# Layer 2's experts in one space of 40 tiles, their results gathered chunk by chunk behind the loop

## The diff under test

Layer 2's two choices share one list of tiles: an expert's slots hold first the tokens that have it as choice 0, then those that have it as choice 1. The list has 2 x 16 + 8 = 40 tiles. The token lists of both choices are accumulated in one bank and read once. All 32 gathers of results are issued behind the last store, 8 for each chunk (4 of either choice). The vector engine adds in the same order. Layers 0 and 3 keep their 24 tiles. The diff, cut to its core:

```diff
-SET = NB + E
-TILES = {l: k * SET for l, k in CHOICES.items()}
+TILES = {l: k * NB + E for l, k in CHOICES.items()}
+MOST = max(TILES.values())
...
-        sorted_y = {(l, k): nc.dram_tensor(f"sorted_y_{l}_{k}", (SET * P, P), F32, kind="Internal").ap() for l, k in sets}
+        sorted_y = {l: nc.dram_tensor(f"sorted_y_{l}", (n * P, P), F32, kind="Internal").ap() for l, n in TILES.items()}
...
+            if last:
+                v.wait_ge(done, k + 1)
+                found = ps[inverse_bank][:, 0:2 * n].rearrange("p (m t) -> p m t", m=2)
...
+                ch.link(v.tensor_copy(token_of[:, 0:n], tokens))
...
+                ins = pe.matmul(ps[inverse_bank][:, 0:2 * n], in_row[:, b, :],
+                                in_tile(n)[:, b].rearrange("p m t -> p (m t)"),
+                                start=(k == 0 and b == 0), stop=(last and b == NB - 1))
...
+            if choices == 2:
+                ch.link(v.tensor_tensor(count, n[:, 0:E], n[:, E:2 * E], ALU.add))
+            else:
+                ch.link(v.tensor_copy(count, n))
...
             for k in range(choices):
                 w = pos[:, :, k * E:(k + 1) * E]
-                ch.link(v.tensor_tensor(w, w, over(first_row[:, k, :], NB), ALU.add))
+                if k:
+                    ch.link(v.tensor_tensor(first_row, first_row, n[:, 0:E], ALU.add))
+                ch.link(v.tensor_tensor(w, w, over(first_row, NB), ALU.add))
...
                     def fetch_back(k, b):
-                        if b == 0:
-                            g.wait_ge(s_st[k], 16 * (SET // GROUP))
...
                     for j in range(nt):
                         fetch(j)
-                        if choices == 2 and j >= nt - NB:
-                            fetch_back(0, j - (nt - NB))
-                    for b in range(NB):
-                        if layer == 0 and b == NB // 2:
-                            norm_c.gpsimd(g)
-                        if layer == 2 and b in (10, 14):
-                            norm_x.power(g, (b - 10) // 4)
-                        fetch_back(choices - 1, b)
+                    g.wait_ge(s_st, 16 * (nt // GROUP))
+                    for c in range(NC):
+                        for k in range(choices):
+                            for b in range(c * TPC, (c + 1) * TPC):
+                                if layer == 0 and b == NB // 2:
+                                    norm_c.gpsimd(g)
+                                if layer == 2 and k == 1 and c >= 2 and b % TPC == 2:
+                                    norm_x.power(g, c - 2)
+                                fetch_back(k, b)
...
-                    for k in range(choices):
-                        for c in range(NC):
+                    for c in range(NC):
+                        for k in range(choices):
                             v.wait_ge(s_back[k][c], 16 * TPC)
```

More of the change, by code:

```diff
@@ L67, in constants @@
     c["own_row"] = rows[:, None].astype(np.float32)
-    c["tiles"] = np.broadcast_to(np.arange(SET, dtype=np.float32), (P, SET)).copy()
+    c["tiles"] = np.broadcast_to(np.arange(MOST, dtype=np.float32), (P, MOST)).copy()
     c["cosT"] = np.tile(cos.T, (2, 1)).copy()
@@ L77 @@
          ("idx", (E,)), ("rbias", (E,)), ("bo1", (P,)), ("router", (3, E)),
-         ("tiles", (SET,)), ("iota", (P,)), ("own_row", (1,)))
+         ("tiles", (MOST,)), ("iota", (P,)), ("own_row", (1,)))
 class Chain:
@@ L158, in build @@
         slots = sb("slots", [P, 2 * NB], I32)
-        tile_expert = sb("tile_expert", [P, max(TILES.values()) + 3], I32)
+        tile_expert = sb("tile_expert", [P, MOST + 3], I32)
         tiles_row, iota, own_row = view["tiles"], view["iota"], view["own_row"]
-        token_of = sb("token_of", [P, max(TILES.values())], I32)
-        sets = [(l, k) for l in CHOICES for k in range(CHOICES[l])]
-        sorted_y = {(l, k): nc.dram_tensor(f"sorted_y_{l}_{k}", (SET * P, P), F32, kind="Internal").ap() for l, k in sets}
+        token_of = sb("token_of", [P, MOST], I32)
+        sorted_y = {l: nc.dram_tensor(f"sorted_y_{l}", (n * P, P), F32, kind="Internal").ap() for l, n in TILES.items()}
         token_rows = {l: nc.dram_tensor(f"token_rows_{l}", (T, P), F32, kind="Internal").ap() for l in CHOICES}
@@ L1079, in build, with in_tile, invert @@
         in_row = kv[:, 0:1024].bitcast(BF16).rearrange("p (b r) -> p b r", b=NB)
-        in_tile = kv[:, 1024:1024 + NB * SET].bitcast(BF16).rearrange("p (b m t) -> p b m t", b=NB, m=2)
         inverse_bank = 3
-        def invert(v, ch, k, slot_of, seen, done):
-            tile, row = kv[:, 1408:1408 + NB], kv[:, 1424:1424 + NB]
+        def in_tile(n):
+            return kv[:, 1024:1024 + NB * n].bitcast(BF16).rearrange("p (b m t) -> p b m t", b=NB, m=2)
+        def invert(v, ch, n, k, last, slot_of, seen, done):
+            tile, row = kv[:, 1664:1664 + NB], kv[:, 1680:1680 + NB]
+            one_hot = in_tile(n)
             ch.link(v.tensor_scalar(tile, slot_of, 1.0 / P, 0.5 / P - 0.5, ALU.mult, ALU.add))
@@ L1091, in invert, with find_tokens @@
                 v.wait_ge(done, k)
[L1092 to L1095, removed]
+            here = kv[:, 1696:1696 + NB * n].rearrange("p (b t) -> p b t", b=NB)
+            ch.link(v.tensor_tensor(here, over(tiles_row[:, 0:n], NB), bc(tile, n), ALU.is_equal))
+            ch.add(v.tensor_tensor(one_hot[:, :, 0, :], here, bc(iota[:, 0:NB], n), ALU.mult))
+            ch.link(v.tensor_scalar(one_hot[:, :, 1, :], here, own_row, None, ALU.mult))
             for c in range(NC):
                 v.tensor_tensor(part(in_row, c), over(iota, TPC), chunk_row(row, c), ALU.is_equal).then_inc(seen, 1)
[L1098 to L1104, removed]
+            if last:
+                v.wait_ge(done, k + 1)
+                found = ps[inverse_bank][:, 0:2 * n].rearrange("p (m t) -> p m t", m=2)
+                tokens = kv[:, 1696:1696 + n]
+                ch.link(v.tensor_copy(tokens, found[:, 1, :]))
+                ch.link(v.scalar_tensor_tensor(out=tokens, in0=found[:, 0, :], scalar=float(P), in1=tokens,
+                                               op0=ALU.mult, op1=ALU.add))
+                ch.link(v.tensor_copy(token_of[:, 0:n], tokens))
         def chunk_row(row, c):
             return bc(row[:, c * TPC:(c + 1) * TPC], P)
-        def find_tokens(pe, k, seen, done):
+        def find_tokens(pe, n, k, last, seen, done):
             for b in range(NB):
@@ L1113, in find_tokens @@
                     pe.wait_ge(seen, NC * k + b // TPC + 1)
-                ins = pe.matmul(ps[inverse_bank][:, 0:2 * SET], in_row[:, b, :],
-                                in_tile[:, b].rearrange("p m t -> p (m t)"), start=(b == 0), stop=(b == NB - 1))
+                ins = pe.matmul(ps[inverse_bank][:, 0:2 * n], in_row[:, b, :],
+                                in_tile(n)[:, b].rearrange("p m t -> p (m t)"),
+                                start=(k == 0 and b == 0), stop=(last and b == NB - 1))
             ins.then_inc(done, 1)
@@ L1124, in place @@
             pads = [work[:, at:at + 24 * kk].rearrange("p (b k) -> p b k", k=kk) for at in (1280, 1664)]
[L1126 to L1130, removed]
+            tiles = [tiny[:, at:at + 12] for at in (0, 24)]
+            count, first_row = tiny[:, 48:48 + E], stat[:, 11, 0:E]
+            nt = choices * NB + E
+            numbers, packed = work[:, 0:nt + 6], work[:, 128:128 + nt + 3]
             ch.add(v.memset(tiny[:, 0:48], 0.0))
@@ L1143, in place @@
             ch.link(v.tensor_tensor(pos, pos, within, ALU.add))
-            ch.link(v.tensor_copy(count, by_choice(n)))
+            if choices == 2:
+                ch.link(v.tensor_tensor(count, n[:, 0:E], n[:, E:2 * E], ALU.add))
+            else:
+                ch.link(v.tensor_copy(count, n))
             ch.link(v.tensor_scalar(count, count, 1.0 / P, (P - 1.0) / P - 0.5 + 0.5 / P, ALU.mult, ALU.add))
@@ L1148, in place @@
             ch.link(v.tensor_scalar(count, count, ROUND, None, ALU.subtract))
-            ch.link(v.tensor_copy(tiles[0][:, :, 4:12], count))
+            ch.link(v.tensor_copy(tiles[0][:, 4:12], count))
             for i, step in enumerate((1, 2, 4)):
                 p0, p1 = tiles[i % 2], tiles[1 - i % 2]
-                ch.link(v.tensor_tensor(p1[:, :, 4:12], p0[:, :, 4:12], p0[:, :, 4 - step:12 - step], ALU.add))
-            end = tiles[1][:, :, 4:12]
+                ch.link(v.tensor_tensor(p1[:, 4:12], p0[:, 4:12], p0[:, 4 - step:12 - step], ALU.add))
+            end = tiles[1][:, 4:12]
             ch.link(v.tensor_tensor(first_row, end, count, ALU.subtract))
@@ L1161, in place @@
                 ch.link(v.tensor_copy(slots[:, k * NB:(k + 1) * NB], stat[:, 10, :]))
[L1162 to L1172, removed]
+                invert(v, ch, nt, k, k == choices - 1, stat[:, 10, :], seen, found)
+            ended = work[:, 256:256 + nt * E].rearrange("p (t e) -> p t e", e=E)
+            ch.link(v.tensor_tensor(ended, bc(tiles_row[:, 0:nt], E), over(end, nt), ALU.is_ge))
```

(21 more changed lines are left out.)

## The program it belongs to

```python
scores = jax.nn.softmax(xf @ Wg.T, axis=-1)
expert_weights, expert_indices = jax.lax.top_k(scores, K)          # K = 2 of E = 8
expert_weights = expert_weights / expert_weights.sum(-1, keepdims=True)
gates = (jax.nn.one_hot(expert_indices, E, dtype=xf.dtype) * expert_weights[..., None]).sum(axis=1)
h1 = _lora_in(xf, W1, b1, A1, B1)          # 128 -> 256, per expert
h3 = _lora_in(xf, W3, b3, A3, B3)
g = jax.nn.silu(h1) * h3
y_e = _lora_out(g, W2, b2, A2, B2)         # 256 -> 128, per expert
y = jnp.einsum('te,ted->td', gates, y_e)
```

## Baseline

| what | value |
|---|---|
| median of 3 runs | 1392.43 us |
| the profiled execution's own time | 1394.79 us |
| its span in the profile | 1392.8 us |
| tensor engine (PE) busy | 1010.3 us, 73% |
| vector engine (DVE) busy | 828.3 us, 59% |
| scalar engine (ACT) busy | 580.2 us, 42% |
| GpSimd (POOL) busy | 540.5 us, 39% |
| fetches by indirect DMA, all layers (line 1421) | 96, 980 ns each on POOL |
| gathers back into `kv` (line 1429; choice 1 of layer 2 goes to `kT`) | 48, 950 ns each on POOL |

### One profiled run, no edit

One profiled execution on the slowest core, in us unless ns is written; L12 is line 12 of the kernel. 1 busy time (PEld: TensorE's weight loads), 2 busy tenths in 40 slices (PEclk: granted clock), 3 DMA queues, 4 the chain that ended last, 5 costly groups with the idle time before them and its releaser, 6 DMA issues. The chain is left out here.

```text
span 1392.8 us, 24079 instructions
## 1 busy us (share of the span) xinstructions
PE 1010.3 (73%) x8470; PEld 716.8 (51%) x8470; DVE 828.3 (59%) x1681; ACT 580.2 (42%) x1665; POOL 540.5 (39%) x515
## 2 busy tenths in 40 slices
PE   4896597159999955655994499716965999994491
PEld 3564354047777743543664255403644777763250
DVE  3676534755555595694775555554765666655632
ACT  3354134135555533133552255413543666671160
POOL 3342123633333464022431146553425666651344
PEclk9798599569999956875996589956986999995595
DMA  9100112300000010000001123310000000000122
GB/s 326 42 2 13 38 27 59 112 8 1 2 1 2 1 18 0 11 30 1 1 3 31 70 55 80 71 30 1 2 2 1 2 2 2 2 2 0 46 61 75
DMA packets 37747, 42.89 MB, mean 31 GB/s; under 512 B 3608, under 2 KB 31648, under 8 KB 36816
## 3 DMA queue, kind: packets, MB, share of 16 engines
q1 hardware_dynamic: 32368, 29.37, 6.8%
q0 software_dynamic: 5120, 10.50, 3.5%
q10 hardware_dynamic: 144, 1.50, 0.3%
HBM read 30.86 MB, written 10.49 MB: 30 GB/s over the span
## 5 line engine op out<-in xcount | busy, mean ns | idle before, releaser
L1421 POOL DMA_INDIRECT oT_s<-token_rows,token_of x96 | 94.1, 980 | 206.6 <-POOLq L1191 111.8
L747 DVE TENSOR_REDUCE kv<-bank 128x8 f32<-128x1024 f32 x96 | 117.0, 1224 | 68.4 <-PE bank L647 68.4
L818 ACT ACTIVATE work<-bank 128x1024 f32<-128x1024 f32 x96 | 98.2, 1023 | 134.7 <-PE bank L656 134.7
L647 PE MATMUL bank<-kv,qT 32*128 32x512 f32 x384 | 114.2, 725 | 16.2 <-POOL kv L619 16.2
L303 PE MATMUL bank<-small,xn 128*128 128x128 f32 x144 | 33.9, 411 | 120.6 <-DVE xn L261 72.0
L2035 POOL TENSOR_TENSOR work<-work,tiny 128x512 f32<-128x512 f32 x64 | 66.4, 1040 | 124.5 <-DVE tiny L1941 124.4
L627 POOL TENSOR_TENSOR kv<-kv,small 128x512 f32<-128x512 f32 x48 | 50.0, 1042 | 153.9 <-DVE kv L755 153.9
L288 POOL TENSOR_TENSOR stat<-stat 128x4 f32<-128x4 f32 x52 | 52.7, 1034 | 143.4 <-DVE stat L254 137.9
L2498 ACT ACTIVATE work<-bank,tiny 128x128 f32<-128x128 f32 x256 | 91.7, 424 | 15.3 <-DVE tiny L2436 15.3
L303 PEld LDWEIGHTS bank<-small,xn 128*128 128x128 f32 x144 | 27.0, 217 | 125.7 <-issue 43.3
L656 PE MATMUL bank<-kv 32*128 32x256 f32 x512 | 77.4, 420 | 0.5 <-ACT work L818 0.5
(11 more groups left out here) (368 smaller groups left out, 2783.5 us busy)
## 6 DMA issues: line engine op xcount, KB each, us to landing
sorted_y<-kv SPq DMA_DIRECT2D x24, 256.0 KB, 2.5
token_rows<-work SPq DMA_DIRECT2D x2, 1024.0 KB, 5.1
arena_a<-in_l_w_dram SPq DMA_DIRECT2D x2, 1024.0 KB, 7.7
work<-in_l_rows_dram SPq DMA_DIRECT2D x1, 2048.0 KB, 9.0
oT_s<-token_rows,token_of POOLq DMA_INDIRECT x96, 2.8
small<-in_small_dram ACTq DMA_DIRECT2D x1, 1460.0 KB, 6.8
two_T<-in_ctxT_dram SPq DMA_DIRECT2D x1, 1024.0 KB, 11.7
arena_a<-in_l_gate_dram SPq DMA_DIRECT2D x1, 1024.0 KB, 9.1
```

Source lines behind the costliest of these rows:

```text
L647: ins = pe.matmul(ps[g], qT[rows(g), blk(b)], km[b % 2][rows(g), :], start=True, stop=True)
L747: v.tensor_reduce(at, banks[:, 2 * h:2 * h + 2, :].rearrange("p g (j k) -> p g j k", j=4), AX_X, ALU.max, negate=True).then_inc(s_mx, 1)
L818: s.activation(prob[b % 2][:, h * 1024:(h + 1) * 1024], banks[:, 4:6, :].rearrange("p g k -> p (g k)"), ACT.Exp, scale=scale)\
L1421: g.indirect_dma_start(tile_in[:, j % GROUP, :], None, token_rows[layer], bass.IndirectOffsetOnAxis(ap=token_of[:, j:j + 1], axis=0))\
```

## Timing with the edit

The kernel needs nearly the same time, 0.22% less.

| kernel | median | ratio to the kernel before, 95% interval |
|---|---|---|
| before | 1393.04 us (20 runs) | |
| changed | 1390.43 us (20 runs) | 0.9978 (0.9971 to 0.9984) |

The changed kernel is 2.6 us faster: 0.19% by the medians, 0.22% by the ratio, with an interval from 0.16% to 0.29%. The span of the profiled execution fell by more, from 1392.8 to 1387.5 us. But 2.3 us of that lie ahead of the changed code: the copy of the gates (`COPY gates`), the last work that both share, starts at 765.32 us before and at 763.06 us after. Another 1.0 us lies behind the stage.

The account below looks back on a forecast made before the run. The prediction took the expert loop's tile pace, then GpSimd's row of gathers behind the last store, as bounds. 19.8 us for 16 more gathers less 20.3 us from the loop gave -0.5 us: 1391.7 us, range 1388.6 to 1395.0 us.

Parts of the forecast that it names:

- The loop: Layer 2's expert loop: 8 of 48 tiles fewer and no gathers in it, so it ends 20.3 us sooner.
- slow end: Layer 2's expert loop from 876 us on: gathers beside fetches slow the pace from 1.91 to 2.56 us per tile.
- the end of the fortieth tile: End of the 40-tile loop: 1.8 tiles left at 876 us, at 1.91 us each, take 3.4 us.
- The gathers behind the store: Behind layer 2's last store: GpSimd's row sets the end; 16 more gathers at 1.24 us cost 19.8 us.
- The order by chunks: Behind the last store: it hides most additions, but the last chunk still waits for all 32 gathers.
- The lists: Slot computation ahead of the loop: fewer, wider vector instructions, taken as zero, perhaps half a microsecond to gain.
- The call: Whole kernel: 1391.7 us, no change that counts; chance of staying within 0.2% given as 0.58.
- The other side: Loop's end slowed by something else: tiles worth only 15.3 us, +4.5 us, 1396.9 us; slower by over 0.2% given 0.17.

## Review

### Why the prediction came close, and which of its steps missed

The main cause of the outcome: the change moved 16 gathers from a place where they cost about 6 us to one where they cost 20.4 us, and that ate nearly all that it won. Layer 2's expert loop became 21.5 us shorter (108.33 to 86.81 us in the two traces). But the stretch from its end to the last chunk's addition grew from 29.96 to 50.33 us. In one space of tiles no result of either choice may be gathered before the last store has landed. GpSimd issues one gather in 1.25 us; it idles for 15.1 us behind its last fetch, and then issues 32 in a row where it issued 16. With choice 0's 16 gathers left out, the changed kernel took 1369.4 us. With those 16 freed of the wait for the last store, in the order by choices and reading other rows of the same size in their place, it took 1376.2 us.

- **The loop.** The prediction let it end 20.3 us sooner: 8 tiles fewer, and no slow end. Both parts were there. The changed kernel with 48 tiles needed 14.8 us more for its loop, 1.85 us per tile. The kernel before, with only its gathers moved out of the loop, needed 6.3 us less. The sum was 1.2 us short, and the failing step is how it placed the end of the fortieth tile. It took 1.8 tiles as left at 876 us and gave each 1.91 us, 3.4 us in all, so that tile 40 would be through at 879.4 us. The trace before has that tile's addition itself (start us, us, what):

```profile
877.69 0.69 DVE L1647 TENSOR_TENSOR q_s<-bank,work 128x512 f32<-128x512 f32 x1 [0.24 <-PE bank L1526]
```

  It ends at 878.38 us, 21.3 us ahead of the last one (899.68 us). A pace of 1.91 us counts an addition and the pause behind it, but the loop ends with the addition. That is 1.0 us of the 1.2. The other 0.2 us is the part of the gathers in the first 40 tiles: the end of tile 40 comes 87.03 us after the first fetch before the change and 86.81 us after it.

  The prediction also had the gathers begin with the slow end, at 876 us. GpSimd's part of the trace before shows gathers of line 1429 earlier; columns: stretch, length, GpSimd busy (times), clock, DMA share, GB/s:

```profile
846.00:856.00 10.00, 0.00 (x0) 1.00 0.29 76
856.00:866.00 10.00, 3.89 (x4) 1.00 0.32 80
866.00:876.00 10.00, 3.81 (x4) 1.00 0.31 81
```

  They begin at 856.10 us. GpSimd had up to four tiles in hand by then, and the tiles passed at nearly the old pace until that stock was used up: from 876 us on they took 2.56 us each. So the 1.91 us were read beside gathers, but this cost the sum almost nothing.

- **The gathers behind the store.** The 16 more gathers were forecast to cost 16 x 1.24 = 19.8 us; the way from the first gather to the last chunk's addition grew by 20.4 us. The mechanism held: with 16 gathers instead of 32 it fell by 20.5 us. The term was 0.6 us too small. The exact pitch of 1.25 us gives 20.0 us. Among the rest are two gathers that follow the norm's work on GpSimd: they held it 1.43 us each, against 1.02 us before the change. Why they took longer is not known.

- **The order by chunks.** The forecast gave no gain to gathering and adding chunk by chunk, since the last chunk still waits for all gathers. In the order by choices the kernel took 0.9974 of the time before, by chunks 0.9978: no difference beyond the intervals.

- **The lists.** The slot computation ahead of the loop was taken as zero, with perhaps half a microsecond to gain; it became 0.3 us shorter.

- **What the sum did not have.** Between the last chunk's addition and layer 3's attention 0.7 us went (14.61 to 13.93). The work in that stretch did not change: up to the scalar engine's last copy it takes 9.16 us before and 9.15 us after. What shrank is the drain with which GpSimd leaves layer 2's block, behind which the other engines wait: 8.03 us before, 7.38 us after. In all seven traces it goes with the number of indirect DMAs that GpSimd issued in layer 2. The three kernels with 80 of them show 8.03 us, the three with 72 show 7.38 or 7.37 us, and the one with 56 shows 6.07 us: 0.08 us for each. So 8 fetches fewer were worth 0.65 us more. That it is the count in this layer that matters is read from these seven kernels and was not tested by itself; the drains of layers 0 and 3, with 40 such DMAs each, are 17 to 19 us long and do not follow this line.

- **The call.** The sum was -0.5 us and the call was no change that counts, at 1391.7 us; on the 1392.43 us of the three runs before, the sum gives 1391.9 us, and the other 0.2 us had no term. Measured were -2.6 us and 1390.43 us, inside the range; the ratio of 0.9978, with an interval of 0.9971 to 0.9984, lies on both sides of the 0.2% that the prediction took as its line. In the stage it was -2.1 us: 1.2 us more from the loop, 0.7 us from the drain and 0.3 us from the lists, less 0.6 us for the gathers. Where two terms of 20 us with opposite signs leave the difference, errors of 1 us decide it; that they did not add up to more is partly luck, as the 1.2 us and the 0.6 us had opposite signs. Why the medians differ by 2.6 us and the stage by 2.1 us is not settled; the interval, 2.2 to 4.0 us, nearly reaches the latter.

- **The other side.** The strongest case against the forecast was that the loop's end is slow for some other reason than the gathers, so that 8 tiles fewer win only the steady pace of 15.3 us and the kernel gets 4.5 us slower. Moving the gathers out of the loop alone took 6.3 us from it, so they were what made the end slow.

- **What the prediction did not see.** It treated "behind the loop" as one place, in which every gather waits for the last store. The kernel before, with choice 0's gathers moved there alone, took 1.0003 (0.9993 to 1.0013) of its time. Choice 0 had a table of its own, so its gathers began right behind the last fetch and paid only 5.2 us behind the loop. With tiles and gathers the same (48 and 32), the merged space was 15.2 us longer behind the loop, of which the other order of the gathers accounts for about 0.6. This dependence, not the number of gathers, is the price of the merge, and it is about what 8 tiles won (14.8 us).

### What to carry to other kernels

When a change merges two buffers so that less work is done, look at which waits are merged with them: here 8 tiles fewer won 14.8 us, and the loss of choice 0's head start cost about 15 us. A row of small indirect DMAs is priced by the engine that issues it (1.25 us each here), so look for that engine's idle time before the last wait and see whether independent issues can fill it. And when two large terms of opposite sign nearly cancel, look up the event itself in the trace where it is there, here the end of the fortieth tile, and do not build it from a pace and a count.

### What the runs showed of the hardware

GpSimd's price for issuing a gather was nearly the same everywhere: a median of 0.94 us, plus 0.30 us of issue, with the matmuls of the loop running beside it and without, and in rows of 16 or 32. Single gathers took up to 1.43 us. Seven such gathers beside the last 8.5 us of the 40-tile loop did not slow it (86.94 us against 86.93 us in the same order with the common wait), whereas 16 in turn with the fetches cost the 48-tile loop 6.3 us. What slowed the loop was in the main GpSimd's time per tile, two issues or 2.5 us against 1.85 us: from 856.10 us on it issues with only 0.30 us between one and the next.

Whether the transfers also stood in each other's way is open. In the kernel before, the eight fetches from 875 us on took 3.4 to 3.8 us from issue to landing, and the three ahead of them 2.5 us. But in the kernel with its gathers moved behind the loop the last six fetches took 3.3 to 3.9 us as well.

GpSimd's drain at the end of layer 2's block took 8.03, 7.38 and 6.07 us with 80, 72 and 56 indirect DMAs issued in it, and layer 3's attention starts only behind it.
